# Reordering the first panel, the norm weight and the first tiles of a fused Macaron block

### What does this kernel compute?

```python
def ffn(x, ln_w, gate_w, up_w, down_w):          # inner size 1792
    nx = x * rsqrt(mean(x * x, -1) + 1e-5) * ln_w
    return (silu(nx @ gate_w.T) * (nx @ up_w.T)) @ down_w.T

# x: (2, 512, 512) f32; layernorm: (x - mean) / sqrt(var + 1e-5)
x = x + 0.5 * ffn(layernorm(x), ...)
x = x + attention(layernorm(x), w_qkv, w_o)      # 32 heads, 8 KV heads, head size 128,
                                                 # causal, bias -slope * sqrt(distance)
x = x + 0.5 * ffn(layernorm(x), ...)             # the same FFN weights again
```

### Which lines change?

The norm weight comes as a 128x4 column table instead of a 128x512 broadcast, and is applied after the transpose, per feature, by ScalarE (high part) and VectorE (low part), in four operations a tile. VectorE subtracts the mean and multiplies by rstd in one operation. The identity is made on GpSimd instead of loaded. The first panel is loaded and split in two halves (gate, up), behind the first tile's normalisation. The fourth tile's mean and sum of squares are made by ScalarE. GpSimd's first subtractions wait for the second normalisation; the second panel's low part is shared by GpSimd and VectorE. The products of the first two chunks go in phases (all high x high, then high x low rows, then low weights). Warm-up products: 16, 2, 2 instead of 12, 2. In the second FFN the VectorE subtractions of step 2 are made a step later and those of step 1 alone.

```diff
-WARM_UP = (12, 2)
+WARM_UP = (16, 2, 2)
...
-FFN2_LOW_ON_DVE = [FFN2_FIRST, FFN2_STEP[0], FFN2_STEP[1] + FFN2_STEP[2]] + FFN2_STEP[3:]
+FFN2_LOW_ON_DVE = [FFN2_FIRST] + FFN2_STEP[0:2] + [FFN2_STEP[2] + FFN2_STEP[3]] + FFN2_STEP[4:]
...
             sp.dma_start(x_tile(0), x_rows[:, 0, :]).then_inc(x_in_sem[0], 16)
-            sp.dma_start(lnw[:, :], ln_w).then_inc(lnw_in, 16)
-            load(STREAM[0])
-            for a in range(2, QT):
-                sp.dma_start(x_tile(a), x_rows[:, a, :]).then_inc(x_in_sem[a], 16)
-            for panel in STREAM[1:RING]:
+            sp.dma_start(raw[0][:, 0:D], w_gu[0][:, 0:D]).then_inc(gate_in, 16)
+            sp.dma_start(raw[0][:, D:PANEL], w_gu[0][:, D:PANEL]).then_inc(raw_in[0], 16)
+            sp.dma_start(x_tile(2), x_rows[:, 2, :]).then_inc(x_in_sem[2], 16)
+            load(STREAM[1])
+            sp.dma_start(x_tile(3), x_rows[:, 3, :]).then_inc(x_in_sem[3], 16)
+            for panel in STREAM[2:RING]:
                 load(panel)
...
+            pool.memset(ident[:, :], 1.0).then_inc(ident_filled, 1)
+            pool.wait_ge(ident_filled, 1)
+            pool.affine_select(ident[:, :], ident[:, :], pattern=[[-1, P]], compare_op=ALU.is_equal, fill=0.0, base=0,
+                               channel_multiplier=1).then_inc(ident_made, 1)
...
+            pool.wait_ge(xn_done, 2)
             for m in range(2):
                 pool.wait_ge(first_high, m + 1)
...
+            pool.wait_ge(second_high, 1)
+            pool.tensor_tensor(gu_lo[0][:, 1, 0, :, :], raw[1][:, 0:D], f(gu_hi[0][:, 1, 0, :, :]),
+                               ALU.subtract).then_inc(second_low, 1)
             rstd_of(2, 1)
-            rstd_of(3, 1)
-            for panel in FFN1_START[1:]:
+            pool.wait_ge(tile3_squared, 1)
+            pool.tensor_scalar(spread[:, 3:4], moments[:, 3, 1:2], (1.0 + EPS) / D, EPS * EPS, ALU.mult,
+                               ALU.add).then_inc(spread_done, 1)
...
+            for panel in FFN1_START[2:]:
...
                     if idx < QT:
-                        act.copy(n_hi[:, ks, a * P:(a + 1) * P], src).then_inc(n_hi_done, 1)
+                        for k in range(ks.start, ks.stop):
+                            act.activation(n_hi[:, k, a * P:(a + 1) * P], psum[:, k * P:(k + 1) * P], ACT.Copy,
+                                           scale=lnw_col[:, k:k + 1]).then_inc(n_hi_done, 1)
...
-            scale(0)
-            scale(1)
+            act.wait_ge(lnw_in, 16)
             n_high(0)
             n_high(1)
-            high(("gu", 1))
-            scale(2)
-            scale(3)
+            act.wait_ge(raw_in[1], 16)
+            act.copy(gu_hi[0][:, 1, 0, :, :], raw[1][:, 0:D]).then_inc(second_high, 1)
+            act.copy(gu_hi[0][:, 1, 1, :, :], raw[1][:, D:PANEL]).then_inc(high_done, 1)
+            act.wait_ge(x_in_sem[3], 16)
+            act.activation(xc[0][:, :], x_tile(3), ACT.Copy, accum_out=row_total[:, 0:1]).then_inc(tile3_summed, 1)
...
+            act.activation(xc[0][:, :], x_tile(3), ACT.Square, bias=row_total[:, 1:2],
+                           accum_out=moments[:, 3, 1:2]).then_inc(tile3_squared, 1)
             n_high(2)
             n_high(3)
...
-            centre(0)
-            centre(1)
-            dve.wait_ge(raw_in[0], 16)
-            for m in range(2):
-                dve.tensor_copy(gu_hi[0][:, 0, m, :, :], raw[0][:, m * D:(m + 1) * D]).then_inc(first_high, 1)
+            normalise(0)
+            dve.wait_ge(gate_in, 16)
+            dve.tensor_copy(gu_hi[0][:, 0, 0, :, :], raw[0][:, 0:D]).then_inc(first_high, 1)
+            normalise(1)
+            dve.wait_ge(raw_in[0], 16)
+            dve.tensor_copy(gu_hi[0][:, 0, 1, :, :], raw[0][:, D:PANEL]).then_inc(first_high, 1)
+            dve.wait_ge(lnw_in, 16)
+            n_low(0)
+            n_low(1)
             dve.wait_ge(x_in_sem[2], 16)
             stats(2)
-            n_low(0)
             aggregate(2)
-            n_low(1)
-            centre(2)
+            dve.wait_ge(high_done, 1)
+            dve.tensor_tensor(gu_lo[0][:, 1, 1, :, :], raw[1][:, D:PANEL], f(gu_hi[0][:, 1, 1, :, :]),
+                              ALU.subtract).then_inc(low_dve_done, 1)
+            normalise(2)
             dve.wait_ge(x_in_sem[3], 16)
-            stats(3)
-            aggregate(3)
-            low(("gu", 1))
-            centre(3)
+            normalise(3)
             n_low(2)
             n_low(3)
...
+            def both(c, weights, rows, tokens, rows_in=None, first=False):
+                for k in range(KT):
+                    if rows_in is not None:
+                        rows_in(k)
+                    for m in range(2):
+                        pe.matmul((ffn_g, ffn_u)[m][c][:, tokens], weights[0][:, c, m, k, :], rows[:, k, tokens],
+                                  start=first and k == 0, stop=False)
...
             turn(0)
+            warm_up(1)
             turn(1)
-            warm_up(1)
+            warm_up(2)
             early, late = slice(0, 2 * P), slice(2 * P, SEQ)
-            pe.wait_ge(first_low, 1)
-            gate_or_up(0, 0, early, newest=1)
+            pe.wait_ge(first_high, 2)
+            both(0, gu_hi, n_hi, early, lambda k: rows_ready(n_hi_done, 1, k), first=True)
+            both(0, gu_hi, n_lo, early, lambda k: rows_ready(n_lo_done, 1, k))
+            pe.wait_ge(first_low, 1)
+            high_low(0, 0, early)
             ready(("gu", 0))
-            gate_or_up(0, 1, early)
+            high_low(0, 1, early)
+            pe.wait_ge(second_high, 1)
+            high_high(1, 0, early)
+            pe.wait_ge(high_done, 1)
+            high_high(1, 1, early)
+            both(1, gu_hi, n_lo, early)
             turn(2)
-            fresh_gate(1, early)
-            gate_or_up(1, 1, early, between=lambda: turn(3))
-            gate_or_up(0, 0, late, newest=QT - 1)
-            gate_or_up(0, 1, late).then_inc(gu_done, 1)
+            pe.wait_ge(second_low, 1)
+            high_low(1, 0, early)
+            turn(3)
+            ready(("gu", 1))
+            high_low(1, 1, early)
+            both(0, gu_hi, n_hi, late, lambda k: rows_ready(n_hi_done, QT - 1, k), first=True)
+            both(0, gu_hi, n_lo, late, lambda k: rows_ready(n_lo_done, QT - 1, k))
+            high_low(0, 0, late)
+            high_low(0, 1, late).then_inc(gu_done, 1)
```

More of the change, by code:

```diff
@@ L111, with macaron_program @@
 JOB, JOBS = job_list()
-def macaron_program(nc, x_in, w_gu, w_d, ln_w, w_k, w_v, w_q, w_o, ident_in, dist_in, out):
+def macaron_program(nc, x_in, w_gu, w_d, ln_w, w_k, w_v, w_q, w_o, dist_in, out):
     ctx = ExitStack()
@@ L137, in macaron_program @@
         dist = place("dist", [P, SEQ], F32)
-        lnw = place("lnw", [P, D], F32)
+        lnw_col = place("lnw_col", [P, KT], F32)
         NLN = 2 * QT + 1
@@ L148, in macaron_program @@
         table_warm = place("table_warm", [P, 4], F32)
+        row_total = place("row_total", [P, 2], F32)
         x_own = place("x_own", [P, D], F32)
@@ L254, in parts_to, with rows_to, vector_stats @@
             return sum(len(turn_parts(i)) for i in range(idx + 1))
+        def rows_to(idx):
+            return sum(KT if i < QT else len(turn_parts(i)) for i in range(idx + 1))
         y2_bank, last_pair_bank = bank[6], bank[2:4]
-        lnw_in, ident_in_sem, dist_in_sem, out_written = (sem(n) for n in ("lnw_in", "ident_in", "dist_in", "out_written"))
+        def vector_stats(idx):
+            return idx + (idx < QT - 1)
+        lnw_in, dist_in_sem, out_written = (sem(n) for n in ("lnw_in", "dist_in", "out_written"))
+        ident_filled, ident_made, gate_in = (sem(n) for n in ("ident_filled", "ident_made", "gate_in"))
+        second_high, second_low = sem("second_high"), sem("second_low")
+        tile3_summed, tile3_mean, tile3_squared = (sem(n) for n in ("tile3_summed", "tile3_mean", "tile3_squared"))
         x_in_sem = [sem(f"x_in{a}") for a in range(QT)]
@@ L262, in macaron_program @@
             sem(n) for n in ("power_set", "stat_done", "moments_done", "spread_done", "rstd_done"))
-        xc_done, xn_done, turned, n_hi_done, n_lo_done, own_copied = (
-            sem(n) for n in ("xc_done", "xn_done", "turned", "n_hi_done", "n_lo_done", "own_copied"))
+        xn_done, turned, n_hi_done, n_lo_done, own_copied = (
+            sem(n) for n in ("xn_done", "turned", "n_hi_done", "n_lo_done", "own_copied"))
         gu_done, silu_done, h_done, h_hi_done, h_lo_done, down_done, y_done, x_added = (
@@ L347, in load @@
                     sp.wait_ge(*low_signal(STREAM[w - RING]))
+                if w == RING + 1:
+                    sp.wait_ge(second_low, 1)
                 sp.dma_start(raw[w % RING][:, :], source(panel)).then_inc(raw_in[w % RING], 16)
             sp.dma_start(x_tile(0), x_rows[:, 0, :]).then_inc(x_in_sem[0], 16)
-            sp.dma_start(lnw[:, :], ln_w).then_inc(lnw_in, 16)
-            load(STREAM[0])
-            for a in range(2, QT):
```

(108 more changed lines are left out.)

### What does the profiler show before the change?

The page is one execution under the profiler, slowest core; times in us unless marked ns, Lnnn a source line. Parts: engine busy times, 40 slices in busy tenths (PEclk is TensorE's granted clock), DMA queues, the critical chain, the costliest instruction groups (busy, mean ns, idle before and its releaser), DMA issues.

```text
span 300.0 us, 4073 instructions; the slowest of 8 cores (297.0 to 300.0 us)
## 1 busy us (share of the span) xinstructions
PE 291.9 (97%) x1540; PEld 249.6 (83%) x1540; DVE 132.9 (44%) x274; ACT 161.4 (54%) x306; POOL 159.0 (53%) x86
## 2 busy tenths in 40 slices
PE   5799999999999999999999999999999999999996
PEld 5699888888888888878888888898989898878785
DVE  1936211111111113683546536364535548356763
ACT  1646323243545442245696777747865768575741
POOL 0834906366585853236098197725955274379400
PEclk9599999999999999999999999999999999999999
DMA  6964723214364744002246438471747255157901
GB/s 174 316 220 140 209 73 108 102 70 138 109 185 133 205 146 140 3 0 78 64 105 192 125 87 261 145 209 20 245 158 203 79 149 204 70 156 238 281 27 35
DMA packets 12259, 42.01 MB, mean 140 GB/s; under 512 B 1360, under 2 KB 1744, under 8 KB 12240
## 3 DMA queue, kind: packets, MB, share of 16 engines
q1 hardware_dynamic: 11952, 41.42, 45.8%
q10 hardware_dynamic: 288, 0.33, 0.4%
HBM read 41.48 MB, written 0.26 MB: 139 GB/s over the span
## 4 chain that ended last, share of the span: by engine, by line
PE 90%; DMA 4%; DVE 2%; POOL 2%; ACT 1%; issue 0%; ACTq 0%
PE bank L893 22%; PE bank L895 22%; PE bank L894 22%; PE bank L1048 3%; PE bank L1081 2%; PE bank L1085 2%; PE bank L1082 2%; POOL gu_lo L386 2%; DMA raw<-w_gu_dram 2%; DMA x_own<-x_dram 2%; PE bank L916 2%; PE bank L1063 1%; PE bank L1071 1%; PE bank L1007 1%; PE bank L901 1%; PE bank L902 1%
## 5 line engine op out<-in xcount | busy, mean ns | idle before, releaser
L386 POOL TENSOR_TENSOR gu_lo<-raw,gu_hi 128x1024 fp32r<-128x1024 f32 x18 | 45.8, 2554 | 46.5 <-ACT gu_hi L456 46.5
L386 POOL TENSOR_TENSOR wq_lo<-raw,wq_hi 128x1024 fp32r<-128x1024 f32 x16 | 38.7, 2439 | 37.0 <-ACT wq_hi L456 37.0
L893 PE MATMUL bank<-n_hi,gu_hi 128*128 128x512 f32 (+1 forms) x116 | 43.1, 372 | 0.0
L894 PE MATMUL bank<-n_lo,gu_hi 128*128 128x512 f32 (+1 forms) x116 | 43.0, 371 | 0.0
L895 PE MATMUL bank<-n_hi,gu_lo 128*128 128x512 f32 (+1 forms) x116 | 43.0, 371 | 0.0
L688 DVE TENSOR_TENSOR hf<-bank,silu 128x512 f32<-128x512 f32 x14 | 9.7, 691 | 66.6 <-ACT silu L482 66.6
L482 ACT ACTIVATE silu<-bank 128x512 f32<-128x512 f32 x14 | 8.4, 597 | 48.7 <-PE bank L895 48.7
L893 PE MATMUL bank<-d_hi,h_hi 128*128 128x512 f32 (+1 forms) x72 | 28.3, 393 | 0.0
L895 PE MATMUL bank<-d_hi,h_lo 128*128 128x512 f32 (+1 forms) x72 | 27.7, 384 | 0.0
L894 PE MATMUL bank<-d_lo,h_hi 128*128 128x512 f32 (+1 forms) x72 | 27.6, 384 | 0.0
L456 ACT CAST gu_hi<-raw 128x1024 fp32r<-128x1024 f32 x23 | 23.8, 1051 | 4.6 <-DMA raw<-w_gu_dram 4.6
(11 more groups left out here) (178 smaller groups left out, 738.6 us busy)
## 6 DMA issues: line engine op xcount, KB each, us to landing
raw<-w_gu_dram SPq DMA_DIRECT2D x24, 512.0 KB, 4.2
raw<-w_q_dram SPq DMA_DIRECT2D x16, 512.0 KB, 3.9
raw<-w_o_dram SPq DMA_DIRECT2D x16, 512.0 KB, 4.1
raw<-w_d_dram SPq DMA_DIRECT2D x12, 512.0 KB, 4.7
raw<-w_k_dram SPq DMA_DIRECT2D x4, 512.0 KB, 3.9
raw<-w_v_dram SPq DMA_DIRECT2D x4, 512.0 KB, 3.6
x_others<-x_dram SPq DMA_DIRECT2D x2, 256.0 KB, 8.5
x_others<-x_dram ACTq DMA_DIRECT2D x1, 256.0 KB, 5.7
```

What stands on the lines that cost most here:

```text
L386: pool.tensor_tensor(lo, raw[w % RING][:, :], f(hi), ALU.subtract).then_inc(low_pool_done, 1)
L893: pe.matmul(dst, w_hi, m_hi, start=first, stop=False)
L894: pe.matmul(dst, w_hi, m_lo, start=False, stop=False)
```

### How fast was the old version?

| | |
|---|---|
| time, median of 3 runs | 301.32 us (300.68 to 302.45) |
| profiled execution's own time | 301.82 us |
| span of its slowest core (the others) | 300.0 us (297.0 to 300.0) |
| PE (matmul) busy | 291.9 us, 97% |
| DVE / ACT / POOL busy | 132.9 / 161.4 / 159.0 us |
| chain that ended last, by engine | PE 90%, DMA 4%, DVE 2%, POOL 2%, ACT 1% |
| HBM over the span | 139 GB/s |

### What was expected?

TensorE, busy for 97% of the span, was taken to bound the kernel, so time could come only from the start and a small stop near the end: 301.3 - 1.8 - 0.3 = 299.2 us, range 297.5 to 301.0.

### Did it help?

The edit saved 0.64% of the run time.

The changed kernel takes 299.88 us (median of 14 runs, 299.09 to 300.99), the kernel before 301.96 us (median of 14). The ratio is 0.9936, 95% interval 0.9920 to 0.9952: 0.64%, or 1.93 us, faster. The profiled execution took 299.93 us, its slowest core 298.2 us.

A forecast was written before the change was run, and what follows sets the result against it.

The forecast's parts named there:

- 1.8 us from the start: Start, before TensorE runs dense: late half begins near 18.2 instead of 20.02 us, and the gain carries through.
- 0.3 us from a stop near the end: End: VectorE's 2.09 us subtraction at 281.08, ahead of the gating product, moved a step later frees about 0.3 us.
- The clock's term: Start: sixteen warm-up products and earlier transposes shorten the pause; clock rising 1 to 3 us earlier returns 0.5 to 1.5 us.
- First transposes 0.7 us earlier: Start: one VectorE pass behind rstd (8.14 us) puts the first transposes at about 8.8 instead of 9.51 us.
- The first products were to start near 10.9: Start: with phases run by which operand exists, products start near 10.9 instead of 12.17 us, held by the second tile's rows.
- up to 0.5 us: Counter-term at the start: short operations and the third and fourth tiles' chains make the late half wait up to 0.5 us.
- The late half was to begin at 18.2 us: Start: late half begins near 18.2 instead of 20.02 us, 1.8 us gained, with TensorE dense behind it.
- The 0.3 us at the end: Second FFN's end: moving VectorE's 2.09 us subtraction from ahead of the gating product frees about 0.3 us.
- The way to a loss: Start: clock low until 14 us, third and fourth tiles late behind GpSimd's queue, late half at 20.5: 301.5 us; slower 0.06.

The follow-up runs named there:

- the old start without the two transfers: Kernel before without the transfers of the broadcast norm weight (256 KB) and the identity (64 KB), the weight not applied: ratio 1.0001 (0.9981 to 1.0022).
- the new start with them: Changed kernel plus two unread transfers, sized and queued as the old norm weight and identity: ratio 0.9963 (0.9943 to 0.9983).

### Why was the prediction right, and where it was wrong?

The forecast was 299.2 us (2.1 us less than a base of 301.3, range 297.5 to 301.0); measured were 299.88 us and 1.93 us less, from a base that 14 runs put at 301.96. The direction and the size held. The terms behind the size did not, and that they add up to nearly the same is in part luck: the forecast took 1.8 us from the start and 0.3 us from a stop near the end, while between the slowest profiled cores (300.0 and 298.2 us) 1.1 us come from the start and 0.7 from the end.

**Main cause: the clock of the core whose rows land late.** On some cores the first rows land only after 5.5 us. In the kernel before, TensorE pauses 3 to 4 us between its warm-up and the first transposes on such a core, the granted clock falls from 1.00 (2.4 GHz) to 0.50 (1.2 GHz), and products run at half rate until about 14 us. The slowest core had such a fall (a mean granted clock of 0.994 or less) in all 60 runs. The kernel before with 28 and 4 warm-up products in place of 12 and 2, and nothing else changed, had no fall in 48 core spans and a ratio of 0.9956 (0.9944 to 0.9969): 1.3 us, where the whole change gives 1.93. It is the largest gain that one edit isolates. For cores whose rows land at 6.5 us, the third chunk (the first that takes all 512 rows at once) starts at 25.91 us before, at 24.79 with the 28 products, at 24.78 in the changed kernel; 0.3 of the first 1.12 us are a longer GpSimd operation, about 0.8 the clock. The Trainium skill, page "TensorE: Matmul & The Clock Gate", section "HAM oscillation — how this bites in real kernels", describes the same: a wait of TensorE for transfers sends its clock back to half rate, and the next work starts slow. This case's trace agrees: 0.57 granted between 10 and 14 us behind a pause of 3.24 us.

**The clock's term was in the sum, with the right size and a wrong route.** The prediction had the longer warm-up and the earlier transposes shorten the pause, the clock rise 1 to 3 us earlier, and 0.5 to 1.5 us come back. The pause did get shorter, 1.54 us on the slowest core instead of 4.00. But the clock doesn't rise earlier, it hardly ever falls (2 of 112 core spans, against 382 of 480). Sixteen warm-up products alone don't do it (ratio 1.0006, 24 of 88 spans still fallen, one in nearly every run), and the reordered start with only twelve leaves 18 of 80. Neither does it alone; in the change the warm-up ends later and the transposes come earlier.

**First transposes 0.7 us earlier: right, 0.6 us, and in part given back.** (The prediction's own rows, 8.14 + 0.75, give 8.89 us and 0.6, not 8.8 and 0.7.) They come 2.65 us behind the landing of the rows instead of 3.28; with the old two operations for centring and scaling put back it was 3.13, and the third chunk came 0.45 us later. The first products were to start near 10.9, held by the second tile's rows; they start at 11.41, held by the short operations on ScalarE, five of which stand in the chain before them (1.42 us). Compared with the kernel before at full clock (its quickest late core with 28 warm-up products), the changed start reaches the first product 0.69 us sooner (4.93 us behind the rows against 5.62) and then needs 13.37 us to the third chunk instead of 12.67. The four short operations per tile take 0.27 us each (2.19 us for eight on ScalarE), and each lets through only two products: sixteen products take 2.45 us on the chain at both halves, where eight behind complete operands take 0.96, so 0.5 us is lost at each half. The prediction had "up to 0.5 us" for the late half alone; the early half pays as much again.

**The late half was to begin at 18.2 us:** it began at 18.66 on the slowest core, 1.4 us earlier than before and not 1.8; the third chunk starts 1.1 us earlier.

**The 0.3 us at the end: the right place, too small on the slowest core, and open in the time.** The forecast moved a VectorE subtraction behind the gating product that TensorE waits for, and read 0.3 us from the wait. In the slowest core of the kernel before, the product behind that stop starts 0.65 us later than in an undisturbed core, both counted from the third chunk. That is nearly all of the 0.7 us which this core loses behind the third chunk (274.1 us to the end instead of 273.4). The reordering does remove it: 14 of 48 profiled cores with the old order show the wait, 1 of 40 with the new one, and in 4 of the 6 profiles with the old order the slowest core is one of them. But the changed kernel with the old order put back has a ratio of 0.9933 (0.9915 to 0.9950) against 0.9936, so no loss is seen; the intervals leave room for 0.3 us and do not show it.

**The way to a loss (301.5 us if the clock stays low and the late half starts at 20.5):** with 2 warm-up products in place of 16, so that the changed kernel does start at half rate, it took 300.81 us, ratio 0.9957. So with a slow start the rest of the change still gains about 1.3 us. The two parts overlap: each is worth 1.3 us alone, and 1.93 together, and with its clock low at the start the changed kernel loses only about 0.6 us, by ratios whose intervals overlap.

Where the rest's 1.3 us lie is not settled. On the one late core of that profile they don't lie between the landing of the rows and the third chunk, which takes 19.82 us, as on the late cores before (19.1 to 20.0). One candidate is the stop at the end, which that core doesn't have (273.5 us from the third chunk on). Another is that fewer cores are late: first statistics after 5.5 us in 4 of 48 profiled cores of the kernels with the new start, in 16 of 40 with the old one. The prediction left this out altogether: it took one core's trace for the kernel. But it can't be the whole, since in 8 of the changed kernel's 14 runs the slowest core still took 298.1 us or more, about as long as the late core of its profile (298.2). Which part of the change makes late cores rarer is open too. The smaller volume is unlikely: in one profile each, the old start without the two transfers still has 3 late cores of 8, and the new start with them has none. The load of the first panel in two halves and the new order of the queue are left, and were not tried alone.

### What carries over to other kernels?

When the time is that of the slowest of eight cores, read all eight before naming a loss: a fix that reaches 7 cores of 8 can measure as nothing, as 22 warm-up products did (13 of 96 spans fallen, ratio 1.0007), and the same fix carried to the last core gave 1.3 us. Size a warm-up by the latest arrival of the first operand on any core, not by a typical one; the price falls on the early cores (with 28 products one whose rows were there at 3.79 us began its transposes at 10.26), which costs nothing as long as another core is slower. Read a loss by the starts of the work before and behind it: a stop that the list of waits gave as 0.3 us delayed the work behind it by 0.65. And an operand cut into pieces starts the consumer earlier, but if each piece takes longer than the work it releases (0.27 us for two products of 0.12), part of the head start is paid back.

### What did the runs show that was not expected?

- The granted clock in the records can read 1.00 while TensorE runs at half rate: in the start with 2 warm-up products four transposes take 1.09 us, and 0.63 us at full rate. Here the durations tell the clock, and the record shows a change only when one comes. The Trainium skill, page "TensorE: Matmul & The Clock Gate", section "Seeing it yourself", warns that such records are not always to be trusted; here the durations bear that out.
- The same rows, loaded by the first transfer of each core, land at very different times on the cores of one execution: the statistics that wait for them start at 3.75 us on core 0 and 6.49 on core 7 of the kernel before.
- The same warm-up takes a different time from core to core: in the kernel before, 24 passes took 4.38 us on core 2 and 5.49 us on core 0. By the durations the clock rises at different moments.
